# Mixture rows gathered by index instead of scattered, in a six-layer Perceiver kernel on one core

### What is the reference?

```python
x = x + L0_xattn(layernorm(x), ctx, ctx, mask)
x = x + L0_attn(layernorm(x))
x = x + L0_ffn(layernorm(x))    # latent attention, then mixture 0: hs + 0.3 * moe_out
x = x + L1_xattn(layernorm(x), ctx, ctx)
x = x + L1_attn(layernorm(x))
x = x + L1_ffn(layernorm(x))    # mixture 1, below

probs = softmax(xf @ router_w.T)
top_w, top_i = top_k(probs, 2)
top_w = top_w / sum(top_w)
comb = einsum('nk,nke->ne', top_w, one_hot(top_i, 8))
h = gelu(einsum('nc,ech->enh', xf, w1))
y = einsum('enh,ehc->enc', h, w2)
out = einsum('ne,enc->nc', comb, y)
```

### Which lines change?

The rows are stored once in token order, at the end of the phase before. The routing builds, with one-hot matrices and 17 small matmuls, the inverse map: for every slot its token row and its gate. GpSimd gathers the rows of each tile by index, two tiles ahead, and after each tile adds its gated result to a copy of x in DRAM with an indirect DMA that accumulates. The DRAM copy becomes x (mixture 0) or is copied to the output (mixture 1). ScalarE and GpSimd split the first expert's first four weight pieces. The clearing of the slot buffers goes, GpSimd's tile loop is unrolled, and two products of layer 1's attention take their loops in another order (the second, not shown, in the same way).

```diff
@@ -269,9 +275,8 @@
...
             sp.wait_ge(zero_made, 1)
-            for sent in core.sent:
-                sp.dma_start(sent.rearrange("(t p) d -> p t d", p=P),
-                             zero[:].unsqueeze(1).to_broadcast([P, ST + 1, D])).then_inc(rows_cleared, 16)
+            for spare in (core.rows_out, *core.sums):
+                sp.dma_start(spare[T * P:(T + 1) * P, :], zero[:]).then_inc(rows_cleared, 16)
@@ -771,6 +777,10 @@
...
+            for t in range(T):
+                sp.wait_ge(r_free[t % SL], USES * (t // SL) + UO + 2)
+                sp.dma_start(core.rows_out[P * t:P * t + P, :], core.rows[:, t, :]).then_inc(rows_stored, 16)
+            sp.wait_ge(rows_stored, 16 * T)
@@ -1056,17 +1066,13 @@
...
+        scan = [sb(f"scan{i}", [P, 4 + T + 1, E]) for i in range(4)]
...
+        lane_hot = core.rows[:, 0:4, :].rearrange("p a (b n) -> p (a b) n", n=P)
+        tile_hot = core.rows[:, 5, 0:2 * T * ST].rearrange("p (i m) -> p i m", m=ST)
+        told = core.rows[:, 6:8, :].rearrange("p a d -> p (a d)")[:, 0:2 * T * 2 * ST].rearrange("p (i c) -> p i c", c=2 * ST)
@@ -1173,17 +1188,20 @@
...
                     sp.dma_start(stage[:, q % RING], src).then_inc(piece_in[q % RING], 16)
+                    if first and q == RING - 1:
+                        sp.dma_start(core.sums[n][0:T * P, :].rearrange("(t p) d -> p t d", p=P), x[:]).then_inc(sums_set, 16)
             loads(0, True)
-            sp.wait_ge(sent, 16 * 2 * T)
             with sp.Fori(1, E) as e:
                 loads(e, False)
             if prefetch:
                 prefetch(sp)
+            sp.wait_ge(y_added, 16 * ST)
             if out is not None:
+                sp.dma_start(out, core.sums[n][0:T * P, :]).then_inc(stored, 16)
...
+            else:
                 for t in range(T):
-                    sp.wait_ge(weighed, 2 * t + 2)
-                    sp.dma_start(out[t * P:t * P + P, :], x[:, t, :]).then_inc(stored, 16)
-                sp.wait_ge(stored, 16 * T)
+                    sp.dma_start(x[:, t, :], core.sums[n][P * t:P * t + P, :]).then_inc(x_in[t], 16)
@@ -1204,47 +1222,67 @@
...
+            dve.wait_ge(pads_set, 1)
+            dve.tensor_tensor(scan[0][:, 4:4 + T, :], pick[:, 0], pick[:, 1], ALU.add).then_inc(picked, 1)
+            for i, back in enumerate((1, 2, 4)):
+                dve.drain()
+                op = dve.tensor_tensor(scan[i + 1][:, 4:4 + T, :], scan[i][:, 4:4 + T, :], scan[i][:, 4 - back:4 + T - back, :],
+                                       ALU.add)
+            op.then_inc(scanned, 1)
...
+            dve.tensor_tensor(pos[:], RP[:, 0, 0:TE].rearrange("p (t e) -> p t e", e=E),
+                              first[:].unsqueeze(1).to_broadcast([P, T, E]), ALU.add)
+            dve.drain()
+            dve.tensor_tensor(posk[:], pos[:].unsqueeze(1).to_broadcast([P, 2, T, E]), pick[:], ALU.mult)
+            dve.drain()
+            dve.tensor_reduce(slotf[:], posk[:].rearrange("p k t e -> p (k t) e"), X, ALU.add)
...
+            dve.scalar_tensor_tensor(tile_hot, tab("tile_id").unsqueeze(1).to_broadcast([P, 2 * T, ST]), float(P),
+                                     tile128[:].unsqueeze(2).to_broadcast([P, 2 * T, ST]), ALU.mult, ALU.is_equal)
+            dve.tensor_tensor(row_part[:].rearrange("p (k t) -> p k t", k=2), minus_lane[:].rearrange("p (k t) -> p k t", k=2),
+                              tab("token").unsqueeze(1).to_broadcast([P, 2, T]), ALU.add)
+            dve.drain()
+            dve.tensor_tensor(told[:, :, 0:ST], tile_hot, row_part[:].unsqueeze(2).to_broadcast([P, 2 * T, ST]), ALU.mult)
+            dve.tensor_tensor(told[:, :, ST:2 * ST].rearrange("p (k t) m -> p k t m", k=2),
+                              tile_hot.rearrange("p (k t) m -> p k t m", k=2),
+                              core.gate[:].rearrange("p t k -> p k t").unsqueeze(3).to_broadcast([P, 2, T, ST]), ALU.mult)
+            for k in range(2):
+                dve.tensor_tensor(lane_hot[:, T * k:T * k + T, :], tab("minus_lane").unsqueeze(1).to_broadcast([P, T, P]),
...
             dve.drain()
...
+            dve.wait_ge(map_made, 1)
+            dve.tensor_copy(core.row_of[:], RP[:, 1, 0:ST]).then_inc(rows_known, 1)
+            dve.tensor_copy(core.gate_of[:], RP[:, 1, ST:2 * ST]).then_inc(gates_known, 1)
@@ -1257,7 +1295,9 @@
...
+                if first:
+                    dve.wait_ge(split, RING)
+                for q in range(RING if first else 0, PIECES):
                     is_w1, c, k = piece(q)
...
             if biased:
-                for c in range(2):
-                    dve.wait_ge(mixT_made, c + 1)
-                    dve.tensor_copy(mixT[:, 4 * c:4 * c + 4, :].rearrange("p t n -> p (t n)"), TP[0:E, c, :]).then_inc(mixT_copied, 1)
-            for t in range(T):
-                if biased:
-                    dve.drain()
+                for t in range(T):
                     dve.wait_ge(b2_made, t + 1)
+                    dve.wait_ge(x_in[t], 16)
                     dve.tensor_tensor(x[:, t, :], x[:, t, :], RP[:, t % 2, :], ALU.add).then_inc(b2_added, 1)
-                for k in range(2):
-                    r = (2 * t + k) % (2 * RING)
-                    dve.drain()
-                    dve.wait_ge(come[r], 16 * ((2 * t + k) // (2 * RING)) + 16)
-                    dve.scalar_tensor_tensor(x[:, t, :], stage[:, r // 2, r % 2, :], core.gate[:, t, k:k + 1], x[:, t, :],
-                                             ALU.mult, ALU.add).then_inc(weighed, 1)
...
         def _(pool):
-            pool.wait_ge(routed, 1)
-            for t in range(T):
-                for k in range(2):
-                    pool.indirect_dma_start(core.sent[n], bass.IndirectOffsetOnAxis(ap=core.slot[:, k, t:t + 1], axis=0),
-                                            core.rows[:, t, :], None).then_inc(sent, 16)
+            for pads in scan:
+                op = pool.memset(pads[:], 0.0)
+            op.then_inc(pads_set, 1)
+
+            def gather(m):
+                pool.wait_ge(xT_made, m)
+                pool.indirect_dma_start(xg, None, core.rows_out,
+                                        bass.IndirectOffsetOnAxis(ap=core.row_of[:, m:m + 1], axis=0)).then_inc(rows_in, 16)
+
+            def scatter(m):
+
+                pool.wait_ge(y_copied, m + 2)
+                if m == 0:
+                    pool.wait_ge(sums_set, 16)
+                else:
+                    pool.wait_ge(y_added, 16 * m)
+                pool.indirect_dma_start(core.sums[n], bass.IndirectOffsetOnAxis(ap=core.row_of[:, m:m + 1], axis=0),
+                                        y, None, compute_op=ALU.add).then_inc(y_added, 16)
...
             def ahead(m, c, e):
+                if c == 0 and m >= 2:
+                    scatter(m - 2)
                 if opens_next(m, c):
                     low_x(m + 1)
+                    if m + 2 < ST:
+                        gather(m + 2)
             def middle(m, c, e):
...
+            def end(m, c, e):
+                if m == ST - 1 and c == 0:
+                    scatter(ST - 2)
+
+            for q in range(RING):
+                is_w1, c, k = piece(q)
+                pool.wait_ge(first_high, q + 1)
+                pool.tensor_tensor(w1l[:, k:k + 2, 512 * c:512 * c + 512], stage[:, q],
+                                   w1h[:, k:k + 2, 512 * c:512 * c + 512].bitcast(F32), ALU.subtract).then_inc(split, 1)
+            pool.wait_ge(rows_known, 1)
+            gather(0)
             low_x(0)
-            run_tiles(pool, lambda m: None, ahead, middle, lambda m, c, e: None)
-
-            pool.wait_ge(y_stored, 16 * ST)
-            pool.wait_ge(split, PIECES * E)
-            for i in range(2 * T):
-                r = i % (2 * RING)
-                if i >= 2 * RING:
-                    pool.wait_ge(weighed, i - 2 * RING + 1)
-                pool.indirect_dma_start(stage[:, r // 2, r % 2, :], None, core.back[n],
-                                        bass.IndirectOffsetOnAxis(ap=core.slot[:, i % 2, i // 2:i // 2 + 1], axis=0)).then_inc(come[r], 16)
+            gather(1)
+            run_tiles(pool, lambda m: None, ahead, middle, end, unrolled=True)
+            scatter(ST - 1)
...
             def end(m, c, e):
                 if c == NC - 1:
-                    wait_count(act, y_stored, 16 * m)
+                    wait_count(act, y_added, 16 * m)
                     act.wait_ge(y_part, NC * m + 2 * NC)
-                    act.activation(y, YP[:, 0, :], ACT.Copy).then_inc(y_copied, 1)
-                    act.wait_ge(y_copied, m + 2)
-                    act.dma_start(core.back[n][ds(m * P, P), :], y).then_inc(y_stored, 16)
-
-            act.wait_ge(sent, 16 * 2 * T)
+                    act.activation(y, YP[:, 0, :], ACT.Copy, scale=core.gate_of[:, ds(m, 1)]).then_inc(y_copied, 1)
+
+            act.sem_inc(y_copied, 1)
+            for q in range(RING):
+                is_w1, c, k = piece(q)
```

(145 more changed lines are left out.)

11 lines of the change are left out of this document (2 added, 9 removed).

### What does the profiler show before the change?

The page is one execution under the profiler, slowest core; times in us unless marked ns, Lnnn a source line. Parts: engine busy times, 40 slices in busy tenths (PEclk is TensorE's granted clock), DMA queues, the critical chain, the costliest instruction groups (busy, mean ns, idle before and its releaser), DMA issues. The chain is left out here.

```text
span 2088.3 us, 39146 instructions
## 1 busy us (share of the span) xinstructions
PE 1801.2 (86%) x14792; PEld 1333.6 (64%) x14793; DVE 947.7 (45%) x1520; ACT 611.9 (29%) x1292; POOL 458.2 (22%) x358
## 2 busy tenths in 40 slices
PE   7999999999687787559999958686399999999993
PEld 5777777777445445348888823334288888888883
DVE  3344444444426335417458044445507473747702
ACT  2333333333211010125555401111133333333331
POOL 1111111110001010143343230000523332323324
PEclk9999999999887797679999968887699999999997
DMA  8711111110020000246447267221705363645404
GB/s 253 287 49 37 34 40 40 40 30 20 18 98 3 3 2 3 68 161 195 150 159 247 91 218 262 74 97 43 253 21 181 107 196 114 196 140 181 141 21 131
DMA packets 121700, 229.95 MB, mean 110 GB/s; under 512 B 9416, under 2 KB 30024, under 8 KB 121616
## 3 DMA queue, kind: packets, MB, share of 16 engines
q1 hardware_dynamic: 102960, 187.30, 27.2%
q10 hardware_dynamic: 13536, 24.65, 3.6%
q0 software_dynamic: 5120, 16.78, 2.4%
HBM read 193.51 MB, written 35.19 MB: 110 GB/s over the span
## 5 line engine op out<-in xcount | busy, mean ns | idle before, releaser
L1311 POOL TENSOR_TENSOR x_hl<-rows,x_hh 128x512 fp32r<-128x512 f32 x138 | 197.7, 1433 | 400.1 <-ACT x_hh L1360 400.1
L1269 DVE CAST x_w1h<-x_stage 128x1024 fp32r<-128x1024 f32 x96 | 104.8, 1092 | 291.0 <-PE x_HP L1411 290.1
L1428 PE MATMUL x_YP<-x_w2l,x_hh 128*128 128x512 f32 x552 | 228.3, 414 | 0.5 <-ACT rows L1366 0.5
L1406 PE MATMUL x_HP<-x_w1l,x_xh 128*128 128x512 f32 x552 | 221.4, 401 | 3.7 <-ACT x_xh L1339 3.7
L1407 PE MATMUL x_HP<-x_w1h,x_xh 128*128 128x512 f32 x552 | 217.4, 394 | 0.0
L1429 PE MATMUL x_YP<-x_w2h,x_hh 128*128 128x512 f32 x552 | 217.0, 393 | 0.0
L1345 ACT ACTIVATE rows<-x_HP 128x512 f32<-128x512 f32 x138 | 82.6, 599 | 387.1 <-PE x_HP L1411 387.1
L303 POOL TENSOR_TENSOR c_ctxl<-c_raw,c_ctxh 128x1024 fp32r<-128x1024 f32 x30 | 71.2, 2376 | 388.3 <-ACT c_ctxh L459 388.3
L1411 PE MATMUL x_HP<-x_w1h,x_xl 128*128 128x512 f32 x552 | 149.3, 393 | 0.0
L1432 PE MATMUL x_YP<-x_w2h,x_hl 128*128 128x512 f32 x552 | 148.6, 391 | 0.0
L1271 DVE TENSOR_TENSOR x_w1l<-x_stage,x_w1h 128x1024 fp32r<-128x1024 f32 x96 | 135.2, 1408 | 7.2
(11 more groups left out here) (255 smaller groups left out, 3100.0 us busy)
## 6 DMA issues: line engine op xcount, KB each, us to landing
x_stage<-in_w SPq DMA_DIRECT2D x192, 512.0 KB, 4.1
l_ctxT<-in_ctxT SPq DMA_DIRECT2D x32, 516.0 KB, 7.6
c_raw<-in_ctxT SPq DMA_DIRECT2D x32, 512.0 KB, 4.1
l_ctxn<-in_ctx SPq DMA_DIRECT2D x32, 512.0 KB, 6.3
sent<-c_zero SPq DMA_DIRECT2D x2, 6144.0 KB, 30.4
rows<-sent ACTq DMA_DIRECT2D x48, 256.0 KB, 3.2
back<-rows ACTq DMA_DIRECT2D x46, 256.0 KB, 2.5
c_maskt<-in_mask SPq DMA_DIRECT2D x8, 514.0 KB
```

The source lines that it names most:

```text
L1269: dve.tensor_copy(high, stage[:, q % RING])
L1311: pool.tensor_tensor(hl[:, 4 * c:4 * c + 4, :].rearrange("p k n -> p (k n)"), g[c % 2], hh[:, 4 * c:4 * c + 4, :].rearrange("p k n -> p (k ...
L1406: pe.matmul(HP[:, c % 2, :], xh[:, k, :], w1l[:, k, cols], start=(k == 0), stop=False)
L1428: pe.matmul(YP[:, 0, :], hh[:, k, :], w2l[:, k, :], start=(k == 0), stop=False)
```

### How long did it take before?

| what | value |
|---|---|
| time, median of 3 runs | 2092.43 us (2092.16 to 2096.76) |
| the profiled execution's own time | 2090.12 us |
| its span | 2088.3 us |
| busy: TensorE matmul / VectorE / ScalarE / GpSimd | 86% / 45% / 29% / 22% |
| TensorE clock granted, mean over the span | 0.916 of full speed |

### What did the forecast say?

The start and end of each mixture were taken as bound by data movement, the tile loops by TensorE. Gains of 20 + 21 + 12 + 13, about 66 us, gave 2026 us, between 2008 and 2050.

### What happened to the run time?

The kernel now needs 3.3% less time.

| kernel | median, us | range, us | runs |
|---|---|---|---|
| before | 2092.3 | 2091.67 to 2096.76 | 4 |
| changed | 2025.55 | 2019.57 to 2027.96 | 4 |

The ratio is 0.967, with a 95% interval of 0.965 to 0.970. The profiled execution of the changed kernel has a span of 2017.8 us, 70.5 less than the span of before. It was the fastest of its four, so its stretches add up to a little more than the medians show.

The account below looks back on a forecast made before the run.

Parts of the forecast that it names:

- the starts of the mixtures: Routing to first transposes: an inverse map and one gather replace sixteen scatters, gaining 20 us in mixture 0, 21 in mixture 1.
- the last end: Mixture 1, last store to end of span: scatter and copy-out take about 18 us instead of 31.5, gaining 13.
- the 5 us: Routing: estimated time beyond the old index for the inverse map's few more VectorE operations and 17 small matmuls.
- weights that come closer to the path: Mixture 1's start: first expert's weight pieces, competing with the 2 MB copy of x, take back 3 to 5 us.
- The tile loops keep their length: Tile loops of both mixtures: bound by TensorE, so their length should not change.
- the way to end slower that the prediction named: Tile loops: GpSimd's gathers and scatters cost 2 us in each of 46 tiles, 92 us, giving about 2118; slower 0.04.
- Mixture 0's end: Last store to last addition: one accumulating scatter, eight reloads and additions take about 16 us instead of 28, gaining 12.
- The reordered products of layer 1 may give a few us: Layer 1's attention: the new loop order of its products may save a few us, not counted in the sum.

### Why the time came near the forecast, and which steps missed

**Main cause.** The change made the kernel 66.8 us faster for two reasons, which lie in different stretches of it. The routing by index shortens the start and the end of both mixtures: with layer 1's loops put back as they were, the changed kernel still took 2047.4 us against 2092.3, so about 45 us are its share. That the scatters at the start and the 16 gathers at each end are what was saved is read from the two traces, where those four stretches became 53 us shorter in all and mixture 0's tiles 8.5 us longer. The parts of this share were not run one by one, except the early split, by which ScalarE and GpSimd split the first expert's first four weight pieces during the routing. The turned loop of layer 1's scores gives the rest: 21.9 us between that kernel and the full change, and 15.9 us when it was the only change to the kernel before (2076.4).

**The time.** Forecast were 2026 us and measured 2025.55. That it came so near is luck, since terms that missed on both sides cancelled. In the profile the starts of the mixtures, mixture 0's tiles and its end gave about 25 us less than forecast (8.8 + 5.1 + 8.5 + 3.0), and layer 1, which the sum left out, and the last end about 25 more (21.1 + 4.0).

**The starts of the mixtures were overrated.** The prediction let the index, the row numbers by which GpSimd gathers, come 5 us later than the old one and the rows 20 and 21 us earlier. The index of mixture 1 came 15.2 us later (25.5 us after the routing's first MAX8 instead of 10.3), and the first transposes only 11.2 and 15.9 us earlier. No row stood behind the 5 us, and two things were left out of them or sized too small. The map's matmuls, counted as part of them, took 7.06 us alone. And the new early split fell on the same path: while GpSimd subtracted the low parts, 2.3 us a piece, four of VectorE's operations in mixture 1's routing, on 8 or 16 elements in each partition, took 1.9 to 2.4 us. With the split taken from GpSimd and ScalarE and given back to VectorE they took 0.17 or 0.18, the index came 17.8 us after the first MAX8, and the stretch fell by 7.5 us in each mixture. So 7.7 of the 15.2 us are the early split's, and 7.5 the map's own, where 5 had been forecast. The prediction took the early split for a help with the weights and did not ask what it does to VectorE.

The Trainium skill, SBUF — State Buffer, section "Who interferes with whom", says that VectorE and GpSimd share a pair of SBUF ports, that the one that comes first keeps it for the whole instruction, and that a VectorE operation with two SBUF inputs or a scalar operation in a two-port mode can be held so, while a reduction is not. By that rule, the trace agrees: the held ones are two-input and scalar operations, 1.9 to 2.4 us beside a subtraction, each ended 0.03 to 0.04 us after the subtraction beside it, and the reduction between them stays at 0.29 us with the subtractions and without.

**Why the early split still cost nothing that can be measured.** The prediction took back 3 to 5 us for weights that come closer to the path. In the changed kernel TensorE waited for no weight piece in mixture 1's first tile. That wait exists, but only where the index comes early: without the early split TensorE waited 4.1 us there for a piece of the second weight and its mean granted clock over 24 us was 0.71 instead of 0.83, and mixture 1's tiles took 6.8 to 7.6 us longer, about half of the 15 us that the two routings had gained. Layer 1 took 3 to 5 us more in the kernels without the early split, with the same code and a mean granted clock of 0.81 to 0.82 against 0.83 to 0.84. About 3 us of it lie in the last 32 records of the router's matmuls, 6.83 us at a clock of 0.50 against 3.77 at 0.94. The kernel before with only its two loops turned shows the same 6.84 us there and 200.8 us for layer 1, so this isn't shown to be the split's doing; why the clock differs there is open. In total the kernel with the split put back took 2019.0 us beside 2022.8, with overlapping intervals.

**The tile loops keep their length: held in mixture 1, missed in mixture 0.** Mixture 1's tiles took 560.5 us against 561.8. Mixture 0's took 297.6 against 289.2. Tile 0's result came 29.7 us after the first transpose instead of 24.9, since the gather of tile 1 was issued 4.4 us after that transpose, behind GpSimd's low part of tile 0, and TensorE waited 2.8 us for it; over 24 us from the first transpose its mean granted clock was 0.77, where it was 0.85 before. The last result waited for the scatter before it (8.8 us after the one before, where it was 6.8). Between these the tiles stayed at 12.3 us, but for one of 13.1 whose scatter took 8.4 us to land. So the way to end slower that the prediction named, GpSimd's gathers and scatters holding up each of 46 tiles by 2 us, did not come about: at a median of 4.8 us from issue to landing, the accumulating scatter has long landed within a tile.

**The ends.** Mixture 0's end gave 9.0 us of 12. From the last scatter to the last addition the prediction put 16 us; it took 19.3, of which 12.1 are the eight additions of the second biases, which follow TensorE's matmuls every 1.7 us. Mixture 1's gave 17.0 of 13, since the 2 MB copy between two places in DRAM landed after 8.5 us, where 13.4, the time of the load of x, had been taken for it.

**"The reordered products of layer 1 may give a few us": the direction held, the size was off by far.** The prediction gave no mechanism and left this term out of its sum. The stretch went from 218.2 to 197.2 us, and 64 records of score matmuls, two for each matmul, from 8.25 to 3.70, or 129 to 58 ns a record. With the old order put back they took 8.22 again. Four batches write four different groups of 32 output partitions; in the old order four matmuls in a row accumulate into the same group, in the new one neighbours go to different groups. The starts of the records show what that does. After: four start within 0.03 us of each other, and the next four about 0.22 us later. Before: they start in ones and then in pairs, 0.22 us apart at a clock of 0.99, and each batch's first record starts with the fifth of the batch before it, so two batches at most were at work at once. The Trainium skill, TensorEngine Tiling (Array Packing), section "Key Properties", says that tiles of the array that differ in position can run at the same time. By that rule, the trace agrees for the scores: the records that start together belong to different batches. The linear product, another product of layer 1 that was reordered in the same way, with only two matmuls, or four records, in a row for each group, took 3.66 before and 3.64 after. Its records show why it had nothing to gain: in the old order too the first records of all four batches start within 0.04 us, and the next four 0.86 us after the first, at a clock of 0.50. Why the old order let two batches overlap in the scores and four in the linear product was not tested.

### What carries over to other kernels?

Read a diff for the hunks that its title leaves out, and price each from its own stretch: a loop order in another phase was worth a third to a quarter of this change. Work moved to an idle engine can still lengthen the path, here by 7.5 us in each routing, so look at what runs beside it. And cut both timelines at the same instructions, since a total that comes out near the forecast can hide terms that missed by 10 to 20 us.

### What did the runs show of the hardware?

- A VectorE operation on 16 elements in each partition took 2.37 us beside a GpSimd subtraction of 128x1024, and 0.17 us without one.
- Records of matmuls of 128x32 by 128x257, two for each, started 129 ns apart on average, mostly in pairs, when four matmuls in a row wrote the same 32 output partitions, and 58 ns apart, in fours, when neighbours wrote different ones. With two in a row (128x32 by 128x512) they started in fours in either order.
- A gather of 128 rows of 2 KB landed 3.6 us after its issue, an accumulating scatter of as many after 4.8 (medians of 46).
- A 2 MB copy from DRAM to DRAM landed 8.5 us after its issue, where 2 MB from SBUF to DRAM took 13.8 with weight loads beside it.
